# Fused attention and mixture-of-experts layer on eight cores: query blocks in another order, shorter lags, and two feed-forward items a tick in the last block

## The chip, the cores and the metric

The kernel runs on the eight NeuronCores of one Trainium2 chip, one batch element of 512 rows to each core, with no traffic between cores. The time is the device time of the slowest core in microseconds (us). Each core has TensorE (PE), VectorE (DVE), ScalarE (ACT), GpSimd (POOL) and SyncE (SP, which only starts transfers here); each runs its own list of instructions in order, and semaphores order them against each other.

## The reference, cut to what matters

```python
def attention(x):                       # 16 heads of 8 columns, 512 rows, causal
    s1, s2 = q @ k1.T * SCALE, q @ k2.T * SCALE          # masked above the diagonal
    attn = softmax(s1) - sigmoid(lambda_logit) * softmax(s2)
    attn = attn / max(sum(abs(attn)), 1e-6)
    return (attn @ v) @ Wo.T
def ffn(x):                             # 8 experts, the two best gates are kept, and a shared one
    scores = softmax(x @ gate_w.T); w, i = top_k(scores, 2)
    y = sum over e of comb[:, e] * ((silu(x @ w1[e]) * (x @ w3[e])) @ w2[e])
    return y + (silu(x @ sw1) * (x @ sw3)) @ sw2
x = x + layernorm(attention(layernorm(x)))
x = x + layernorm(ffn(layernorm(x)))
```

## The kernel before, in words

The 512 query rows of a core are four blocks of 128. A block's scores reach back over the rows before it, so a head of block 0 has 128 score columns, one of block 1 has 256, one of block 2 has 384 and one of block 3 has 512 (`span`, line 184). One head of one block is one tick of a software pipeline that all engines walk through: tick t starts head t % 16 of block t // 16, and there are 64 such ticks, then a tail (`TICKS`, line 177). Every engine has its own loop over the ticks, and its order inside a tick is written out by hand.

What happens to head u: TensorE makes two score regions in a ring of three banks S (`scores`, line 909), VectorE takes the negated row maxima (`row_max`, line 701), ScalarE the two exponentials with their sums (line 548). `LAG_C` ticks later GpSimd makes the coefficient from the sums (lines 489 and 490) and, for every second head of blocks 2 and 3, also combines the two exponentials (lines 498 and 500); `LAG_X` ticks after the exponential VectorE combines them for the other heads (line 821). `LAG_XT` ticks after it TensorE transposes the result (line 1005), one tick later ScalarE copies it to SBUF (line 579) and, in blocks 2 and 3, takes the absolute sum (line 585), and at `LAG_V` TensorE multiplies with the values, four heads together (line 1029). The last values of block b are at tick `last_values[b]`.

From there a block's own tail runs, one step here and one there, in ticks counted from `last_values` (the tables `HOPS` for TensorE, `STEPS` for VectorE, `STD_ATT`, `STD_X1`, `GATE_EXP` and others): copy of the output (osb, line 570), transposes (line 944), division, transpose, product with Wo (line 953), layernorm, residual (x1, line 751), layernorm (n2), its transpose (n2T, line 958), logits and the gate's routing steps (`route`).

The feed-forward part of a block is 13 items. An item is the w1 and w3 products of two chunks of hidden columns (line 985: four matmuls, of which the profile shows each as two rows, so eight), a tanh on ScalarE one tick later (line 564), and two products on VectorE (act, line 808, and gact, line 841). Then come the down products, three groups a block (line 1051), and for the last block nine small ones. `room(t)` (line 152) says how many items a tick takes: one during the attention, none from tick 64 until one tick past the last values, and two afterwards. A planner loop (lines 156 to 174) gives each item its tick, from `FFN_START` ticks after the block's last values. Items of the attention phase and its flush use the two banks H in turn, `bank_of[k] = k % HRING` (line 234), and item k waits until the gact of item k-2 is done (`waits_for`, line 978). Later items have four banks.

The q and k operands of blocks 1 to 3 are written to scratch in HBM and read back, in four groups of heads (line 914 waits for them at heads 0, 4, 8 and 12 of block 1); the weights come on the same queue. Matmuls on zeros keep TensorE busy at the start: twelve at first, two later, and two in each of the ticks 1 to `LAG_XT` - 1 (line 988).

Of the kernel before, what the change touches and what calls it, by code (L numbers as in the profile page):

```python
# [24 lines left out]
ALU, ACT, AX = mybir.AluOpType, mybir.ActivationFunctionType, mybir.AxisListType  # L25
P = 128
# [3 lines left out]
def build(T, D, H, E, HID, SH):  # L30
# [6 lines left out]
    NJ = T // P  # L37
# [3 lines left out]
    HEADS = NJ * H  # L41
    PARTS = 3
# [46 lines left out]
    LAG_C, LAG_X, LAG_XT, LAG_V = 2, 3, 5, 7  # L89
# [16 lines left out]
    HOPS = [HOPS_FIRST] * (NJ - 2) + [HOPS_NEXT, HOPS_LAST]  # L106
    STEPS = [STEPS_FIRST] * (NJ - 2) + [STEPS_NEXT, STEPS_LAST]
# [7 lines left out]
    FFN_START = (10, 10, 7, 7)  # L115
    STD_ATT = (6, 6, 5, 5)
    STD_X1 = (8, 8, 6, 6)
    OSB = (1, 1, 1, 1)
    GATE_EXP = (11, 11, 8, 8)
# [21 lines left out]
    NO_DOWN = [NO_DOWN_FIRST] * (NJ - 2) + [(0, 1, 2, 3, 4, 6, 7, 8)] * 2  # L141
# [10 lines left out]
    def room(t):  # L152

        return 1 if t < HEADS - EARLY else FLUSH_ROOM if HEADS <= t <= last_values[-1] + 1 else 2

# [28 lines left out]
    def span(t):  # L184

        return P * (t // H + 1)
# [55 lines left out]
    with ctx:  # L242
# [122 lines left out]
        def _(sp):  # L365
# [237 lines left out]
        def _(dve):  # L603
# [102 lines left out]
            for t in range(TICKS):  # L706
# [3 lines left out]
                def short_steps(p):  # L710
# [168 lines left out]
        def _(pe):  # L879
# [28 lines left out]
            for t in range(TICKS):  # L908
                def scores(f):
# [85 lines left out]
                if taken:  # L995
# [6 lines left out]
                    for w, u in enumerate(taken):  # L1002
                        for c in range(u // H + 1):
# [7 lines left out]
                if 0 <= u < HEADS and u % G == G - 1:  # L1011
                    grp = u // G
                    j, g = grp // NG, grp % NG
# [8 lines left out]
                    if g == 0 and j:  # L1022
                        pe.wait_ge(o_evac, j)
# [58 lines left out]
```

## Time and profile before

| | |
|---|---|
| median of 3 runs | 215.8 us (215.6 to 218.67) |
| the profiled execution's own time | 215.42 us |
| its span, slowest core (core 1) | 214.0 us |
| spans of the cores | 203.5 to 214.0 us |
| PE, DVE, ACT, POOL busy, core 1 | 85%, 75%, 62%, 48% |

The profile is of one execution. The span runs from a core's first to its last instruction; 1.4 us of the execution lie around it. Busy shares are means over stages with different limits, so the stages are read one by one. The granted clock is TensorE's, 1.00 for 2.4 GHz and 0.50 for 1.2 GHz.

### The profile page before, as it was taken

To read this page: it belongs to the slowest core of one execution; us is meant where nothing else is said; L and a number is where in the kernel's file an instruction comes from. 1 tells how busy PE (TensorE), PEld (TensorE's weight loads), DVE (VectorE), ACT (ScalarE), POOL (GpSimd) and SP (SyncE) were. 2 spreads that over 40 slices of the span, in tenths; PEclk is the share of its full clock that TensorE was granted. 3 is DMA by queue.
4 is the path that set the end of the run, shared out by engine and by line. 5 is a ranking of instruction groups with operands and counts; after the bars stand their busy time and mean duration, and the time that the engine had idled before them with its cause. 6 is when DMAs were issued, how large, how long until landed. Compare 5 with 4: busy or idle time off the path is not lost.

```text
span 214.0 us, 5436 instructions; the slowest of 8 cores (203.5 to 214.0 us)
## 1 busy us (share of the span) xinstructions
PE 180.9 (85%) x1400; PEld 141.1 (66%) x1400; DVE 159.7 (75%) x447; ACT 133.2 (62%) x444; POOL 102.9 (48%) x199
## 2 busy tenths in 40 slices
PE   6799977755589799899899698997986899999980
PEld 2354544433368488678487586686875799999980
DVE  2456999981877988789889989799985177587552
ACT  4158799783447665999998779997982222222200
POOL 6307005850484567657888878578862013212001
PEclk9979996585856969999999999999998898888886
DMA  3726679999100000000000000000000000000000
GB/s 111 259 79 170 147 169 197 294 206 217 23 0 0 3 2 0 6 0 3 2 2 3 0 14 6 0 3 0 3 3 12 3 0 3 0 2 2 15 0 12
DMA packets 8349, 10.54 MB, mean 49 GB/s; under 512 B 864, under 2 KB 7328, under 8 KB 8320
## 3 DMA queue, kind: packets, MB, share of 16 engines
q1 hardware_dynamic: 7904, 10.07, 18.7%
q8 instruction: 12, 0.20, 0.4%
q10 hardware_dynamic: 416, 0.14, 0.2%
q14 instruction: 17, 0.14, 0.2%
HBM read 8.76 MB, written 1.44 MB: 48 GB/s over the span
## 4 chain that ended last, share of the span: by engine, by line
PE 41%; issue 15%; DVE 10%; POOL 10%; SPq 9%; DMA 7%; ACT 4%; POOLq 1%; DVEq 1%; ACTq 0%
PE H L985 11%; PE S L985 6%; DMA k_stack<-k_parts 6%; SPq L393 5%; PE OB L1029 4%; PE OB L1051 4%; PE S L928 3%; PE XB L1005 3%; POOL rz L489 3%; PE S L1051 3%; DVE nm L701 2%; PE YB L1051 2%; ACT ex L548 2%; DMA xin<-x 2%; POOL yacc L513 2%
## 5 line engine op out<-in xcount | busy, mean ns | idle before, releaser
L548 ACT ACTIVATE ex<-S,nm 128x128 f32<-128x128 f32 (+3 forms) x128 | 67.5, 555 | 15.9 <-DVE nm L701 15.8
L701 DVE TENSOR_REDUCE nm<-S 128x1 f32<-128x384 f32 (+3 forms) x88 | 54.7, 634 | 11.3 <-PE S L931 11.1
L928 PE MATMUL S<-k_stack,q_stack 72*128 72x256 bf16 (+2 forms) x96 | 31.3, 363 | 15.8 <-ACT ex L548 8.7
L489 POOL TENSOR_TENSOR rz<-Z,minus_one 128x1 f32<-128x1 f32 x48 | 28.1, 585 | 23.0 <-ACT ex L548 22.7
L985 PE MATMUL H<-n2T,w1s 128*128 128x128 f32 x160 | 28.4, 304 | 3.1 <-DVE gact L841 2.6
L548 ACT ACTIVATION_READ_ACCUMULATOR ex<-S,nm 128x1 f32 x128 | 29.7, 232 | 0.0
L579 ACT COPY xT<-XB 128x512 f32<-128x512 f32 (+2 forms) x45 | 24.0, 534 | 7.8 <-PE XB L1005 7.7
L564 ACT ACTIVATE th<-H 128x256 f32<-128x256 f32 x40 | 15.9, 397 | 20.0 <-PE H L985 19.9
L985 PEld LDWEIGHTS H<-n2T,w1s 128*128 128x128 f32 x160 | 23.2, 209 | 6.5 <-issue 4.6
L1005 PE MATMUL XB<-ident,ex 128*128 128x128 f32 x148 | 26.4, 297 | 1.0 <-DVE ex L821 0.7
L928 PEld LDWEIGHTS S<-k_stack,q_stack 72*128 72x128 bf16 x96 | 9.6, 107 | 26.5 <-issue 25.4
L821 DVE SCALAR_TENSOR_TENSOR ex<-ex,negc 128x128 f32<-128x128 f32 (+3 forms) x49 | 25.7, 537 | 1.0 <-POOL negc L490 0.4
L985 PE MATMUL H<-n2T,w3s 128*128 128x128 f32 x160 | 26.3, 291 | 0.0
L931 PE MATMUL S<-maskb,identb 128*128 128x128 bf16 (+2 forms) x88 | 23.4, 265 | 0.0
L985 PEld LDWEIGHTS H<-n2T,w3s 128*128 128x128 f32 x160 | 23.1, 208 | 0.0
L490 POOL TENSOR_SCALAR negc<-Z,rz,nlam 128x1 f32<-128x1 f32 x48 | 18.8, 392 | 8.8 <-POOL rz L489 8.8
L1005 PEld LDWEIGHTS XB<-ident,ex 128*128 128x128 f32 x148 | 19.6, 155 | 2.9 <-issue 2.0
L808 DVE SCALAR_TENSOR_TENSOR act<-th,H 128x256 f32<-128x256 f32 x40 | 16.3, 411 | 3.6 <-ACT th L564 3.5
L585 ACT ACTIVATE ex<-ex 128x384 f32<-128x384 f32 (+1 forms) x30 | 18.4, 614 | 0.0
L500 POOL TENSOR_TENSOR ex<-scaled,ex 128x384 f32<-128x384 f32 (+1 forms) x15 | 17.0, 1133 | 2.2
L841 DVE TENSOR_TENSOR gact<-act,H 128x256 f32<-128x256 f32 x40 | 16.1, 414 | 1.4 <-DVE act L808 0.7
L1029 PE MATMUL OB<-xT,vpad 128*32 128x128 f32 x320 | 16.4, 311 | 0.0
(151 smaller groups left out, 299.3 us busy)
## 6 DMA issues: line engine op xcount, KB each, us to landing
k_stack<-k_parts SPq DMA_DIRECT2D x24, 96.0 KB
w1s<-w SPq DMA_DIRECT2D x1, 1408.0 KB, 9.4
w3s<-w SPq DMA_DIRECT2D x1, 1408.0 KB, 10.6
q_stack<-q_parts SPq DMA_DIRECT2D x4, 288.0 KB
w2s<-w_full SPq DMA_DIRECT2D x1, 1024.0 KB, 12.5
k_parts<-parts SPq DMA_DIRECT2D x6, 128.0 KB, 2.3
q_parts<-parts SPq DMA_DIRECT2D x3, 128.0 KB, 2.3
w2s<-w_rest SPq DMA_DIRECT2D x1, 384.0 KB, 14.5
```

What stands on the lines that cost most here:

```text
L489: then_wait(gp.tensor_tensor(rz[:, i:i + 1], Z[:, zb, 1, h:h + 1], minus_one[:, :], ALU.pow))
L490: gp.tensor_scalar(negc[:, i:i + 1], Z[:, zb, 0, h:h + 1], rz[:, i:i + 1], nlam[:, h:h + 1], ALU.mult, ALU.mult).then_inc(negc_ready, 1)
L548: ins = nc.scalar.activation(ex[:, u % EXR, m, 0:N], S[f % RING][:, c * N:(c + 1) * N], ACT.Exp, bias=nm[:, u % NMR, m:m + 1], scale=1.0, ...
L579: nc.scalar.copy(xT[:, grp % 2, u % G:u % G + w, 0:N], xt_banks[xt_bank[unit_of[u]]][:, 0:w * N].rearrange("p (w n) -> p w n", n=N)).then_ ...
L701: v.tensor_reduce(dst, src, AX.X, ALU.max, negate=True).then_inc(nm_ready, 1)
L821: v.scalar_tensor_tensor(out=ex[:, buf, 0, 0:N], in0=ex[:, buf, 1, 0:N], scalar=negc[:, u % 4:u % 4 + 1], in1=ex[:, buf, 0, 0:N], op0=ALU. ...
L928: mm(sbank[:, c * N:(c + 1) * N], stacks[0][:, h, j * P:(j + 1) * P], stacks[1 + m][:, h, 0:N], start=(c == 0), stop=False, skip_group_che ...
L931: mm(diagonal, identb[:, :], maskb[:, 0:w, :], start=False, stop=True, skip_group_check=True).then_inc(s_full, 1)
L985: last = mm(hb[:, col:col + P], ws[:, ITEM * i + c, :], n2T[:, b, :], start=True, stop=True)
L1005: last = tr(xt_banks[xt_bank[k]][:, col:col + P], ex[:, u % EXR, 0, c * P:(c + 1) * P], ident[:, :])
L1029: last = mm(OB[QUAD * i:QUAD * (i + 1), g * P:(g + 1) * P], vpad[:, c, G * g + i, :], xT[:, grp % 2, i, c * P:(c + 1) * P], start=(c == 0) ...
L1051: last = mm(products[:, i * D:(i + 1) * D], gact[0:rows, ch, :], w2s[0:rows, ch, :], start=(c == 0), stop=(c == len(groups[e]) - 1))
```

## The change

The blocks are done in the order 0, 3, 2, 1 (`ORDER`): wherever a size or a row position of a block is used, the position in time is looked up in that table first. The block in ticks 16 to 31 now has 512 score columns, that in ticks 32 to 47 has 384, and that in ticks 48 to 63 has 256. `LAG_C`, `LAG_X`, `LAG_XT` and `LAG_V` go from 2, 3, 5, 7 to 1, 2, 3, 5. All blocks but the last now use the tables `HOPS_NEXT` and `STEPS_NEXT`, with their shorter distances, and `FFN_START`, `STD_ATT`, `STD_X1`, `GATE_EXP` and `NO_DOWN` follow. `room` is one below tick 48 and two in ticks 48 to 63. With that the planner puts the 13 items of the first block at ticks 27 to 39 (32 to 44 before), those of the second at 43 to 51 (48 to 60), ten of the third at 59 to 63 (three at 61 to 63), and the other three at 70 and 71; the last block's start at 75 (77). Ticks 48 to 51 and 59 to 63 take two items.

```diff
+    ORDER = (0, 3, 2, 1)
-    LAG_C, LAG_X, LAG_XT, LAG_V = 2, 3, 5, 7
+    LAG_C, LAG_X, LAG_XT, LAG_V = 1, 2, 3, 5
-    HOPS = [HOPS_FIRST] * (NJ - 2) + [HOPS_NEXT, HOPS_LAST]
-    STEPS = [STEPS_FIRST] * (NJ - 2) + [STEPS_NEXT, STEPS_LAST]
+    HOPS = [HOPS_NEXT] * (NJ - 1) + [HOPS_LAST]
+    STEPS = [STEPS_NEXT] * (NJ - 1) + [STEPS_LAST]
-    FFN_START = (10, 10, 7, 7)
+    FFN_START = (7, 7, 7, 7)
...
     def room(t):
 
-        return 1 if t < HEADS - EARLY else FLUSH_ROOM if HEADS <= t <= last_values[-1] + 1 else 2
+        return 1 if t < HEADS - H else 2 if t < HEADS else FLUSH_ROOM if HEADS <= t <= last_values[-1] + 1 else 2
...
     def span(t):
 
-        return P * (t // H + 1)
+        return P * (ORDER[min(t // H, NJ - 1)] + 1)
...
-                            h, j = u % H, u // H
+                            h, j = u % H, ORDER[u // H]
...
-                        for c in range(u // H + 1):
+                        for c in range(ORDER[u // H] + 1):
```

TensorE's list at ticks 62 to 65, the end of the attention part, kernel before (XB and S: banks of the transposes; H: banks of the items; YB: bank of the tail and the down products):

```order
L985 MATMUL H<-n2T,w1s 128x128 [waits g_done]
L985 MATMUL H<-n2T,w1s 128x128
L985 MATMUL H<-n2T,w3s 128x128 x2
L1005 MATMUL XB<-ident,ex 128x128 [waits x_dve,xt_evac]
L1005 MATMUL XB<-ident,ex 128x128 x3
L1051 MATMUL YB<-w2s,gact 128x128 [waits y_used,g_done]
L1051 MATMUL YB<-w2s,gact 128x128 x8
L1005 MATMUL XB<-ident,ex 128x128 [waits x_pool,xt_evac]
```

The same list at ticks 62 to 64 after the change:

```order
L990 MATMUL H<-n2T,w1s 128x128 [waits g_done]
L990 MATMUL H<-n2T,w1s 128x128
L990 MATMUL H<-n2T,w3s 128x128 x2
L990 MATMUL H<-n2T,w1s 128x128 [waits g_done]
L990 MATMUL H<-n2T,w1s 128x128
L990 MATMUL H<-n2T,w3s 128x128 x2
L1010 MATMUL XB<-ident,ex 128x128 [waits x_dve,xt_evac]
L1010 MATMUL XB<-ident,ex 128x128 x3
L1057 MATMUL YB<-w2s,gact 128x128 [waits y_used,g_done]
L1057 MATMUL YB<-w2s,gact 128x128 x7
```

Two items now stand together, each with its wait for a gact of VectorE, where one stood.

VectorE's list in the same place, before: one act and one gact in a tick, with the combination of the exponentials (ex) between them.

```order
L701 TENSOR_REDUCE nm<-S 128x1 [waits s_full] x2
L808 SCALAR_TENSOR_TENSOR act<-th,H 128x256 [waits th_ready]
L821 SCALAR_TENSOR_TENSOR ex<-ex,negc 128x512 [waits negc_ready]
L841 TENSOR_TENSOR gact<-act,H 128x256 [waits dve_order,y_full]
L629 TENSOR_SCALAR yacc<-yacc,mv_out,rstd_out 128x128 [waits rs_out]
```

After: both acts, the combination, then both gacts.

```order
L706 TENSOR_REDUCE nm<-S 128x2 [waits s_full]
L694 TENSOR_TENSOR gtv<-gtv,cum 128x8 [waits dve_order]
L813 SCALAR_TENSOR_TENSOR act<-th,H 128x256 [waits th_ready] x2
L696 TENSOR_TENSOR comb<-gtv,sc 128x8 [waits dve_order]
L826 SCALAR_TENSOR_TENSOR ex<-ex,negc 128x256 [waits negc_ready]
L846 TENSOR_TENSOR gact<-act,H 128x256 [waits dve_order,y_full] x2
```

The gact that TensorE's next item waits for stands behind two acts and the combination.

TensorE's list after the change from the last block's transposes (osb) to its first item, ticks 69 to 75:

```order
L949 MATMUL YB<-ident,osb 128x128 x3
L1057 MATMUL OB<-w2s,gact 128x128 [waits o_evac,s_free,g_done]
L1057 MATMUL OB<-w2s,gact 128x128 x8
L990 MATMUL S<-n2T,w1s 128x128 [waits s_free]
L990 MATMUL S<-n2T,w1s 128x128
...
L958 MATMUL YB<-wp,onT 128x128 [waits y_used]
L1057 MATMUL S<-w2s,gact 128x128 [waits o_evac,s_free,g_done]
L1057 MATMUL S<-w2s,gact 128x128 x8
L963 MATMUL YB<-ident,n 128x128 [waits y_used,n2_ready]
L990 MATMUL H<-n2T,w1s 128x128 [waits y_used,g_done]
```

Between the two ends of that chain stand three items and two down products; before, ten items and two down products stood there.

## Rows read from the trace of the kernel before

**Rows 1.** The page: TensorE and ScalarE in 40 slices, granted clock, DMA share.
```profile
PE   6799977755589799899899698997986899999980
ACT  4158799783447665999998779997982222222200
PEclk9979996585856969999999999999998898888886
DMA  3726679999100000000000000000000000000000
```
**Rows 2.** Spans and granted clocks of cores.
```profile
core 0: 213.8 us, clock 0.851
core 1: 214.0 us, clock 0.874
core 4: 203.5 us, clock 0.921
```
**Rows 3.** Windows of core 1, by stage: busy, granted clock, DMA.
```profile
core 1: us, PE busy (x) PEld busy (x) DVE busy (x) ACT busy (x) POOL busy (x), PEclk, DMA share, GB/s
32.80:61.50 28.70, 18.41 (x127) 12.04 (x127) 21.27 (x52) 19.25 (x74) 14.91 (x31) 0.64 0.74 171
61.50:105.40 43.90, 40.33 (x345) 32.54 (x338) 37.04 (x100) 34.05 (x114) 27.92 (x53) 0.88 0.01 2
105.40:152.60 47.20, 42.39 (x388) 33.92 (x390) 43.13 (x102) 41.61 (x127) 37.34 (x64) 1.00 0.01 3
152.60:167.50 14.90, 12.07 (x146) 10.27 (x141) 9.83 (x30) 8.64 (x25) 6.92 (x14) 0.89 0.02 7
167.50:184.00 16.50, 15.81 (x124) 15.56 (x125) 10.18 (x31) 4.38 (x11) 2.39 (x6) 0.89 0.01 2
184.00:212.00 28.00, 24.08 (x176) 23.39 (x174) 17.38 (x59) 5.38 (x15) 4.21 (x10) 0.81 0.01 4
```
**Rows 4.** The chain that ended last, core 1: its longest wait for a transfer.
```profile
38.57 11.96 DMA k_stack<-k_parts
```
**Rows 5.** Core 0: keep-up matmuls, the block in ticks 16 to 31.
```profile
23.53 1.91 PE L992 MATMUL XB<-zeros 128*128 128x512 bf16 x4
38.10:61.40 23.30, 19.06 (x130) 12.23 (x127) 20.94 (x52) 19.12 (x74) 14.77 (x31) 0.65 0.51 123
```
**Rows 6.** Timeline of ScalarE, core 1, one tick of block 3.
```profile
131.05 0.70 ACT L548 ACTIVATE ex<-S,nm 128x512 f32<-128x512 f32 x1
...
131.71 0.40 ACT L564 ACTIVATE th<-H 128x256 f32<-128x256 f32 x1
131.98 0.61 ACT L579 COPY xT<-XB 128x512 f32<-128x512 f32 x1
132.44 0.68 ACT L585 ACTIVATE ex<-ex 128x512 f32<-128x512 f32 x1
...
133.73 0.73 ACT L548 ACTIVATE ex<-S,nm 128x512 f32<-128x512 f32 x1
```
**Rows 7.** Timeline of ScalarE, core 1, two ticks of block 1.
```profile
36.90 0.63 ACT L548 ACTIVATE ex<-S,nm 128x256 f32<-128x256 f32 x1
...
39.56 0.49 ACT L548 ACTIVATE ex<-S,nm 128x256 f32<-128x256 f32 x1
```
**Rows 8.** Timeline, core 1: down product in block 3, and the last item of all.
```profile
123.56 2.39 PE L1051 MATMUL YB<-w2s,gact 128*128 128x128 f32 x16
...
203.91 0.71 PE L985 MATMUL H<-n2T,w3s 128*128 128x128 f32 x4
...
204.72 0.38 ACT L564 ACTIVATE th<-H 128x256 f32<-128x256 f32 x1 [1.48 <-PE H L985]
205.20 0.42 DVE L808 SCALAR_TENSOR_TENSOR act<-th,H 128x256 f32<-128x256 f32 x1 [0.51 <-ACT th L564]
205.79 0.42 DVE L841 TENSOR_TENSOR gact<-act,H 128x256 f32<-128x256 f32 x1 [0.17 <-DVE act L808]
```
**Rows 9.** The last block's chain, core 1, from output copy to n2T.
```profile
167.46 0.59 ACT L570 COPY osb<-OB 128x512 f32<-128x512 f32 x1 [3.41 <-PE OB L1029]
168.19 0.63 PE L944 MATMUL YB<-ident,osb 128*128 128x128 f32 x4 [0.82 <-ACT osb L570]
172.34 0.39 PE L953 MATMUL YB<-wp,onT 128*128 128x128 f32 x2
177.14 0.19 POOL L454 TENSOR_SCALAR ve_x<-mv_x 128x1 f32<-128x1 f32 x1 [2.21 <-DVE mv_x L626]
178.13 0.64 DVE L629 TENSOR_SCALAR n<-x,mv_x,rstd_x 128x128 f32<-128x128 f32 x1
181.22 0.31 PE L958 MATMUL YB<-ident,n 128*128 128x128 f32 x1
183.75 0.71 PE L985 MATMUL H<-n2T,w1s 128*128 128x128 f32 x4
```

More of the change, by code:

```diff
@@ L113, in build @@
         steps.update({k: divmod(tick * POSITIONS + position + k, POSITIONS) for k in range(ROUTE_STEPS)})
-    FFN_START = (10, 10, 7, 7)
-    STD_ATT = (6, 6, 5, 5)
-    STD_X1 = (8, 8, 6, 6)
+    FFN_START = (7, 7, 7, 7)
+    STD_ATT = (5, 5, 5, 5)
+    STD_X1 = (6, 6, 6, 6)
     OSB = (1, 1, 1, 1)
-    GATE_EXP = (11, 11, 8, 8)
+    GATE_EXP = (8, 8, 8, 8)
     STD_OUT = 5
@@ L140, in build @@
     NO_DOWN_FIRST = (0, 1, 2, 3, 4, 5, 7, 8, 9, 10)
-    NO_DOWN = [NO_DOWN_FIRST] * (NJ - 2) + [(0, 1, 2, 3, 4, 6, 7, 8)] * 2
+    NO_DOWN = [(0, 1, 2, 3, 4, 6, 7, 8)] * NJ
     VPAD_TICK, W3_AFTER = 1, 2
@@ L192, in build @@
         both = [(t, 0), (t, 1), (t + 1, 0), (t + 1, 1)]
-        fit = max(1, 512 // (P * (t // H + 1)))
+        fit = max(1, 512 // span(t))
         fit = 4 if fit >= 4 else 2 if fit >= 2 else 1
@@ L213, in abs_on_act @@
     def abs_on_act(t):
-        return t // H >= 2 and t < HEADS - ABS_LAST and (ABS_2 if t // H == 2 else ABS_3)[t % 4] == 1
-    x_on_pool = [u // H >= 2 and u < HEADS - POOL_LAST and (POOL_2 if u // H == 2 else POOL_3)[u % 4] == 1 for u in range(HEADS)]
+        size = ORDER[min(t // H, NJ - 1)]
+        return size >= 2 and t < HEADS - ABS_LAST and (ABS_2 if size == 2 else ABS_3)[t % 4] == 1
+    x_on_pool = [size >= 2 and u < HEADS - POOL_LAST and (POOL_2 if size == 2 else POOL_3)[u % 4] == 1
+                 for u in range(HEADS) for size in [ORDER[u // H]]]
     XT_RING = 3
@@ L420, in _ @@
                 sp.wait_ge(out_ready, b + 1)
-                sp.dma_start(out[b * P:(b + 1) * P, :], yacc[:, b, :]).then_inc(out_stored, 16)
+                sp.dma_start(out[ORDER[b] * P:(ORDER[b] + 1) * P, :], yacc[:, b, :]).then_inc(out_stored, 16)
             sp.wait_ge(out_stored, 16 * NJ)
@@ L750, in short_steps @@
                         dve.wait_ge(y_used, y_number["wo", b] + 1)
-                        mark["x1"] = note(v.tensor_tensor(x1[:, b, :], aon[:, :], xin[:, b, :], ALU.add))
+                        mark["x1"] = note(v.tensor_tensor(x1[:, b, :], aon[:, :], xin[:, ORDER[b], :], ALU.add))
                     b = due("x1_stats", t, p)
@@ L1012, in _ @@
                     grp = u // G
-                    j, g = grp // NG, grp % NG
+                    slot, g = grp // NG, grp % NG
+                    j = ORDER[slot]
                     order = [(c, i) for c in range(j + 1) for i in range(G)]
@@ L1021, in _ @@
                         pe.wait_ge(rest_ready, 2)
-                    if g == 0 and j:
-                        pe.wait_ge(o_evac, j)
+                    if g == 0 and slot:
+                        pe.wait_ge(o_evac, slot)
                     if grp < HEADS // G - 1:
```

## Prediction

> **What bounds the kernel now.** I read the page's slices first, then the spans of the cores, then windows by stage, then the timeline inside ticks. The slices [rows 1] show three regimes. Up to about a quarter of the span DMA is nearly full, and after that it is nothing. In the middle TensorE and ScalarE stand at nine tenths. In the last fifth TensorE is at nine and ScalarE at two: that is feed-forward work alone. The windows [rows 3] put numbers to it on core 1. Block 1 takes 28.7 us with every engine partly idle. Block 2 takes 43.9 and block 3, from its first exponential to its last, 47.2, with VectorE, TensorE and ScalarE at 91, 90 and 88%. From the last exponential to the output copy 14.9 us pass (the flush). The next 16.5 belong to leftover items of block 2, which cover the tail of block 3, and the last 28.0 to block 3's own feed-forward part. In block 1 the end is set by a transfer on core 1 [rows 4], but core 0 comes to block 1 at 38.1, 5 us later, and does it in 23.3 us [rows 5], so both leave it at about 61.5. The stall on core 1 is waiting that core 0 has elsewhere. As the slowest core counts, removing that stall is worth nothing by itself. I therefore make the sum on core 0's entry into tick 16, with core 1's rows for the rest.
>
> **The change part by part.**
>
> Start. The keep-up matmuls of ticks 3 and 4 go: four took 1.91 us on core 0 at the half clock, and TensorE was the engine that others waited for there [rows 5]. Tick 16 comes at 38.1 - 1.9 = 36.2. Bounds: 36.2 and 38.1.
>
> Ticks 16 to 31, now 512 columns. In such a tick ScalarE has no gap: two exponentials, tanh, copy, absolute sum, 131.05 to 133.73 = 2.68 us [rows 6]. Block 3 took 47.2 for 15 ticks [rows 3], 3.15 each, so 50.3 for 16. Now it carries 5 items instead of 16: 11 x 0.27 (start of tanh to start of copy [rows 6]) = 3.0 less. The three down products in it go: one occupies TensorE for 2.39 us [rows 8], about half of it beside other engines' work; I take 1.4 each, 4.2 in all. In the first four ticks ScalarE copies 128-column heads and takes no absolute sum, in place of 384 columns: some 0.7 less each, an estimate from the 512-column copy and sum (0.46 and 0.63 from start to start), so 2.8. That makes 40.3. Its transfers should no longer show: the last group is at hand by 50.6 (38.57 + 11.96 [rows 4]), and tick 28 would be reached at 36.2 + 12 x 2.5 = 66. Bounds: 37 (every tick at ScalarE's pace: 5 x 2.68, 7 x 2.41, 4 x 1.7 are 37.1) and 45 (see the slower rival).
>
> Ticks 32 to 47, now alone with 384 columns after a 512 block. Block 2 took 43.9 with the same 13 items [rows 3]. One more down product falls in: +1.4. The leftovers of the block ahead are 512 columns with absolute sums instead of 256 without: +0.87 in four ticks, +3.5. But the granted clock was 0.88 in that stretch and would be up already, since the 512-column block loads TensorE more: I take 4.0 back, from bounds 0 and 6 (0.12 of 43.9 us is 5.3 in all). Sum 44.8.
>
> Ticks 48 to 63, now 256 columns, from the first to the last exponential. A pair of ticks took 39.56 - 36.90 = 2.66 us in block 1 [rows 7], so 1.33 a tick: 15 x 1.33 = 20.0. Here two items a tick meet two banks. The next tick's first item waits for the gact of this tick's first, which stands on VectorE behind the act of the second and the combination. From the last rows of an item to the end of its gact are 203.91 + 0.71 = 204.62 to 206.21 = 1.6 us with nothing between [rows 8]; with the combination of 0.4 in the gap of 0.17 between act and gact it is 1.8, and 0.1 to TensorE. Two items take TensorE 1.8 us. The loop is 3.7 us a tick, 2.3 more than 1.33, and it closes seven times (ticks 48 to 51 and 59 to 63): 16.2. The end tick of the first run costs 1.4 more and the entry of the second 1.4. Four down products at about 1.1 are 4.4 and the tail and routing steps 3.1, both estimates from what block 3's ticks are over 2.68. Sum 46.5. Bounds: 40 (items at their TensorE time, all else hidden) and 52.
>
> Flush. From the last exponential to the output copy it was 14.9. Two ticks of lag less and half the columns: the last items 1.9 + 1.0, two acts, combination and gacts 2.2, transposes 0.7, copy 0.7, the last values 0.9 (16 rows instead of 32), and hand-overs 0.6: 8.0. Bounds 6.5 and 10.
>
> Tail of the last block, output copy to its first item. Before: 167.46 to 183.75 = 16.3, covered by ten items. Now three items and two down products stand there. 0.73 to the transposes [rows 9], 0.5 for them, 2.0 for a down product and 2.7 for the three items, at which the product with Wo starts (6.1 us in). From Wo to n it was 178.13 - 172.34 = 5.8, with about 1.2 of waiting behind other work, so 4.6; then 0.45 to the transpose, 0.4 copy, 0.6 to the first item: 12.2. TensorE idles here for about 3 us, as the second down product ends at 8.5. Bounds 11 and 15.
>
> Rest. 183.75 to the last store at 211.6 is 27.9; one down product of 18 rows leaves it (2.4 at the 0.81 clock): 25.4. Then 2.2 to the end of the span.
>
> Sum: 36.2 + 40.3 + 44.8 + 46.5 + 8.0 + 12.2 + 25.4 + 2.2 = 215.6 us of span, against 214.0. With the 1.4 us that the profiled execution has around its span it is 217.0, against its own 215.42, +0.7%. The median before, 215.8, is 0.4 above that execution, which I leave within the rounding. The moved items gain little: seven leave a stretch where each costs 0.9 to 1.06 us and come to one where each costs about 1.15, and what the flush gives back the loops take.
>
> The granted clock was 0.81 in the last 28 us on core 1 [rows 3], and core 4, which had 0.92 on the mean, ended 10.5 us earlier [rows 2]. The Trainium skill ("TensorE: Matmul & The Clock Gate", Part 1) states that a peak-current limiter takes a whole die to 13/16 of the clock once three of its cores run dense matmuls. The figure of 0.81 agrees, but that the whole die falls does not fit cores with 0.92. By the rule the shorter dense stretch would still be slowed, which the 25.4 taken from the slowed rows already holds.
>
> **The rivals.**
>
> Faster: the attention part runs at its engines' paces. For it speaks that ScalarE's 2.68 us tick was reached without a gap, and that the clock was low in the first third. Then the stages are 38, 40.5 and 41 instead of 40.3, 44.8 and 46.5, and the time is 217.0 - 12.1 = 204.9. Against it: block 3 took 3.15 a tick at the full clock.
>
> Slower: the combination of a head and its transposes are now one tick apart, where they were two. TensorE's transposes stand ahead of the next scores, and VectorE's row maximum of these scores stands ahead of the next combination. On each head that VectorE combines this closes a loop: row maximum 0.6, act 0.33, combination 0.74, eight transposes 0.9, scores 0.44, hand-overs 0.2, that is 3.2 us against ScalarE's 2.68. It decides from the point where two such ticks take longer than 2 x 2.68, that is when VectorE has a tail or routing step in them. At 0.5 us on 16 heads it is 8 us: 225.0. With it goes a half clock after TensorE's idle stretch ahead of the last items, 2 to 3 us. Against it: every second head is GpSimd's and outside the loop.
>
> The change may also do less than it says: two items a tick fall in only 9 of 16 ticks, because the middle ones have no item ready. That is in the sum already.
>
> **How the numbers follow.** The forecast of the sum (time within about 4 us of 217) has 0.38, the faster rival 0.30, the slower one 0.32. A measurement of this kernel can tell about 2% from no change, 211.5 to 220.1 us. So: faster 0.30, within 0.38, slower 0.32. The range reaches from the faster rival's 205 to a little past the slower one's, 226. The likeliest case alone spans 212 to 220.
>
> **What would show it.** Right: no wait for k_stack in the chain on core 1; exponentials of ticks 59 to 62 about 3.7 us apart, TensorE waiting for gact in them; about 8 us from the last exponential to the output copy; some 12 us from there to the last block's first item, with an idle TensorE of about 3 us. Wrong: ticks 48 to 51 at 3 us or less (loop not closed), or 512-column ticks without items well over 2.7 us with TensorE waiting for VectorE's combination (the slower rival), or a granted clock that stays at 0.5 in ticks 16 to 31.

## The result, and the profile after

The changed kernel takes 242.1 us (median of 4 runs, 240.2 to 242.6; two more took 243.1 and 243.3), where the kernel before took 215.7 beside it (median of 4). The ratio is 1.124, 95% interval 1.111 to 1.138. The executions of a kernel fall into faster ones and ones some per cent slower, with a lower granted clock on some cores: the medians below hold all of them, the ratios compare the faster ones alone. The forecast was 217.0, no measurable change, with a range to 226: the time lies 16 us above its end.

The same slices as in [rows 1], now of core 5, TensorE, ScalarE, granted clock and DMA:

```profile
PE   6899984898779999997999897988676779699991
ACT  3365545879988994988896836475534211023110
PEclk9975555555777888888888888888899958668886
DMA  4756789960000000000000000000000000000000
```

In the last third of [rows 1] TensorE stood mostly at eight and nine; now it has sixes and sevens in the 29th to 33rd slice (168 to 198 us, the end of the last block, the flush and the tail). The clock reads 0.5 in seven slices in a row, and then 0.7 and 0.8, not 0.9 and more, for the rest of the attention part. The spans and mean clocks of three cores, as in [rows 2]:

```profile
core 0: 230.3 us, clock 0.877
...
core 4: 240.3 us, clock 0.757
core 5: 240.5 us, clock 0.760
```

Two different losses are to be kept apart here. Core 0 never had a clock of 0.81, and is already 14.7 us over the sum of the prediction (215.6). Core 5, one of the two slowest, ended 10.2 us after it. The windows of core 0 by stage answer to [rows 3] and [rows 5]: ticks 16 to 31, 32 to 47, first to last exponential of the last block, flush, tail, and the rest to the last store.

```profile
core 0: us, PE busy (x) PEld busy (x) DVE busy (x) ACT busy (x) POOL busy (x), PEclk, DMA share, GB/s
39.50:82.60 43.10, 35.41 (x247) 21.54 (x248) 33.41 (x78) 38.44 (x111) 29.91 (x48) 0.75 0.34 70
82.60:127.50 44.90, 41.30 (x398) 33.62 (x396) 37.28 (x96) 38.65 (x131) 31.94 (x58) 0.96 0.01 2
127.50:176.80 49.30, 36.93 (x328) 30.80 (x326) 35.17 (x97) 26.94 (x96) 24.09 (x53) 0.93 0.02 4
176.80:190.40 13.60, 9.36 (x92) 8.06 (x92) 8.61 (x22) 4.35 (x12) 1.80 (x4) 1.00 0.00 1
190.40:203.30 12.90, 8.20 (x68) 7.73 (x69) 5.79 (x18) 1.74 (x4) 3.27 (x8) 1.00 0.01 2
203.30:228.00 24.70, 20.55 (x158) 19.69 (x158) 15.85 (x57) 5.38 (x15) 2.47 (x7) 0.93 0.01 4
```

Against the terms of the sum, with core 5 beside core 0:

| term | predicted | core 0 | over | core 5 | over |
|---|---|---|---|---|---|
| start to tick 16 | 36.2 | 39.5 | +3.3 | 42.1 | +5.9 |
| ticks 16 to 31 | 40.3 | 43.1 | +2.8 | 43.6 | +3.3 |
| ticks 32 to 47 | 44.8 | 44.9 | +0.1 | 47.7 | +2.9 |
| last block, 15 ticks | 46.5 | 49.3 | +2.8 | 48.5 | +2.0 |
| flush | 8.0 | 13.6 | +5.6 | 14.1 | +6.1 |
| tail | 12.2 | 12.9 | +0.7 | 14.8 | +2.6 |
| rest and end | 27.6 | 27.0 | -0.6 | 29.8 | +2.2 |
| sum | 215.6 | 230.3 | +14.7 | 240.5 | +24.9 |

In the third window no engine is full: TensorE is busy 75%, VectorE 71%, ScalarE 55%. That is a stage made of waits. The longest stands at ticks 49 to 51. The timeline of core 0 there, kernel after:

```profile
131.45 0.68 PE L990 MATMUL H<-n2T,w1s 128*128 128x128 f32 x4 [2.17 <-DVE gact L846]
...
134.93 4.38 PE L1057 MATMUL YB<-w2s,gact 128*128 128x128 f32 x16
134.94 0.74 DVE L846 TENSOR_TENSOR gact<-act,H 128x256 f32<-128x256 f32 x2
...
139.10 0.62 PE L933 MATMUL S<-k_stack,q_stack 72*128 72x256 bf16 x2
...
139.55 0.56 DVE L870 TENSOR_TENSOR yexp<-YB,comb 128x384 f32<-128x384 f32 x1 [3.87 <-PE YB L1057]
139.67 0.61 PE L990 MATMUL H<-n2T,w1s 128*128 128x128 f32 x4
...
140.79 0.68 DVE L706 TENSOR_REDUCE nm<-S 128x2 f32<-128x512 f32 x1
140.82 0.38 ACT L569 ACTIVATE th<-H 128x256 f32<-128x256 f32 x1 [5.35 <-PE H L990]
...
141.46 0.49 PE L1010 MATMUL XB<-ident,ex 128*128 128x128 f32 x3
...
142.04 0.48 ACT L584 COPY xT<-XB 128x384 f32<-128x384 f32 x1
...
142.41 0.53 ACT L590 ACTIVATE ex<-ex 128x384 f32<-128x384 f32 x1
...
142.93 0.46 ACT L553 ACTIVATE ex<-S,nm 128x256 f32<-128x256 f32 x1
...
143.49 0.68 PE L990 MATMUL H<-n2T,w1s 128*128 128x128 f32 x4 [1.22 <-DVE gact L846]
```

TensorE waits 2.17 us for a gact, its clock is at 0.50 from 132.8 to 139.6 us, and the down product takes 4.38 us, where it took 2.39 [rows 8]. 8.5 us pass between the exponentials of ticks 50 and 51. VectorE, in order, waits 3.87 us for the down product, with yexp (what it makes of the product) at the head of its list and the next row maximum behind it. That is the longest wait, but not what sets the tick. The row maximum ends at 141.47, and the exponential begins only at 142.93: on ScalarE it stands behind the tanh of two items, the copy of the transposes and an absolute sum, and those wait for TensorE. The chain that ended last has these pieces on the same core, all from TensorE's own list:

```profile
133.56 1.44 PE OB L1035 x24
135.00 4.31 PE YB L1057 x16
139.31 0.41 PE S L933 x2
...
139.83 1.80 PE H L990 x16
```

So the down product at the half clock, the scores and the pair of items stand one behind the other; from the items the chain goes over tanh, act and gact to the next pair at 143.49. The flush on the same core, with the starts of the pairs of ticks 59 to 61 ahead of it:

```profile
165.63 0.68 PE L990 MATMUL H<-n2T,w1s 128*128 128x128 f32 x4 [0.32 <-DVE n2T L771]
...
169.72 0.68 PE L990 MATMUL H<-n2T,w1s 128*128 128x128 f32 x4 [1.60 <-DVE gact L846]
...
174.44 0.68 PE L990 MATMUL H<-n2T,w1s 128*128 128x128 f32 x4 [1.25 <-DVE gact L846]
...
175.85 0.61 PE L990 MATMUL H<-n2T,w3s 128*128 128x128 f32 x4
...
176.84 0.47 ACT L553 ACTIVATE ex<-S,nm 128x256 f32<-128x256 f32 x1
...
178.41 0.68 PE L990 MATMUL H<-n2T,w1s 128*128 128x128 f32 x4 [1.95 <-DVE gact L846]
...
180.71 2.34 PE L1057 MATMUL YB<-w2s,gact 128*128 128x128 f32 x16
...
182.88 0.61 PE L990 MATMUL H<-n2T,w1s 128*128 128x128 f32 x4
...
190.41 0.59 ACT L575 COPY osb<-OB 128x512 f32<-128x512 f32 x1 [0.97 <-PE OB L1035]
```

When ScalarE begins the last head, TensorE has just ended the items of tick 61. The pairs of ticks 62 and 63 and a down product still lie ahead, all inside the flush.

### The profile page after: what moved, and what is told of

The parts are those of the page before. It is cut to its first block, busy times and chain, and to the rows that moved or that the text cites. A ratio compares the mean times of both kernels' runs of the same rounds, so it can differ in the third digit from the quotient of the medians.

```text
span 240.5 us, 5438 instructions; the slowest of 8 cores (230.3 to 240.5 us)
## 1 busy us (share of the span) xinstructions
PE 202.0 (84%) x1396; PEld 152.7 (63%) x1396; DVE 158.6 (66%) x444; ACT 137.3 (57%) x448; POOL 102.2 (43%) x201
## 4 chain that ended last, share of the span: by engine, by line
PE 62%; DVE 13%; issue 12%; ACT 7%; POOL 2%; DMA 1%; DVEq 1%; POOLq 0%; ACTq 0%
PE H L990 19%; PE YB L1057 7%; PE S L927 6%; PE S L933 6%; PE XB L1010 5%; PE OB L1035 5%; PE S L936 3%; ACT ex L553 3%; PE S L990 3%; PE OB L1057 3%; DVE nm L706 2%; DVE ex L826 2%; DVE gact L846 2%; DMA xin<-x 1%; PE S L1057 1%
## 5 line engine op out<-in xcount | busy, mean ns | idle before, releaser
L706 DVE TENSOR_REDUCE nm<-S 128x1 f32<-128x512 f32 (+3 forms) x88 | 54.8, 634 | 20.4 <-PE S L936 20.2
L933 PE MATMUL S<-k_stack,q_stack 72*128 72x512 bf16 (+2 forms) x96 | 35.3, 400 | 10.6 <-ACT ex L553 10.0
L990 PE MATMUL H<-n2T,w1s 128*128 128x128 f32 x176 | 33.0, 317 | 9.8 <-DVE gact L846 8.5
L990 PEld LDWEIGHTS H<-n2T,w1s 128*128 128x128 f32 x176 | 27.0, 220 | 14.7 <-issue 13.7
L1010 PE MATMUL XB<-ident,ex 128*128 128x128 f32 x160 | 32.5, 329 | 3.2 <-DVE ex L826 2.3
L584 ACT COPY xT<-XB 128x512 f32<-128x512 f32 (+2 forms) x48 | 25.0, 522 | 16.1 <-PE XB L1010 15.6
L990 PE MATMUL H<-n2T,w3s 128*128 128x128 f32 x176 | 31.0, 306 | 0.0
L1010 PEld LDWEIGHTS XB<-ident,ex 128*128 128x128 f32 x160 | 23.1, 170 | 8.8 <-issue 8.5
L990 PEld LDWEIGHTS H<-n2T,w3s 128*128 128x128 f32 x176 | 27.3, 222 | 0.0
L505 POOL TENSOR_TENSOR ex<-scaled,ex 128x512 f32<-128x512 f32 (+1 forms) x16 | 20.0, 1249 | 2.4
L1057 PE MATMUL YB<-w2s,gact 128*128 128x128 f32 (+2 forms) x120 | 18.5, 312 | 1.0 <-DVE aon L634 1.0
L590 ACT ACTIVATE ex<-ex 128x512 f32<-128x512 f32 (+1 forms) x32 | 19.2, 600 | 0.0
L1057 PEld LDWEIGHTS YB<-w2s,gact 128*128 128x128 f32 (+2 forms) x120 | 16.6, 217 | 2.7 <-issue 1.7
## 6 DMA issues: line engine op xcount, KB each, us to landing
w3s<-w SPq DMA_DIRECT2D x1, 1408.0 KB, 10.7
w2s<-w_full SPq DMA_DIRECT2D x1, 1024.0 KB, 13.5
```

The lines of the kernel that those rows point to most:

```text
L505: gp.tensor_tensor(ex[:, buf, 0, 0:N], scaled[:, 0:N], ex[:, buf, 0, 0:N], ALU.add).then_inc(x_pool, 1)
L584: nc.scalar.copy(xT[:, grp % 2, u % G:u % G + w, 0:N], xt_banks[xt_bank[unit_of[u]]][:, 0:w * N].rearrange("p (w n) -> p w n", n=N)).then_ ...
L590: nc.scalar.activation(X, X, ACT.Abs, accum_out=sab[:, (u // H) % 2, u % H:u % H + 1]).then_inc(abs_ready, 1)
L706: v.tensor_reduce(dst, src, AX.X, ALU.max, negate=True).then_inc(nm_ready, 1)
L933: mm(sbank[:, c * N:(c + 1) * N], stacks[0][:, h, j * P:(j + 1) * P], stacks[1 + m][:, h, 0:N], start=(c == 0), stop=False, skip_group_che ...
L990: last = mm(hb[:, col:col + P], ws[:, ITEM * i + c, :], n2T[:, b, :], start=True, stop=True)
```

## The experiments

All times are medians of the slowest core, each beside runs of the kernel before on the same chip. In the tables of stages each number is the median over the eight cores of the profiled execution, from the start times of the first exponential, of those of ticks 16, 32, 48 and 63, of the last osb copy, of the last block's first item, and of the last instruction. The first four kernels are the changed kernel with one part undone at a time, or two:

```diff
 a_room1       return 1 if t < HEADS else FLUSH_ROOM if ...        one item a tick again
 a_order0123   ORDER = (0, 1, 2, 3)
 a_lags_old    LAG_C, LAG_X, LAG_XT, LAG_V = 2, 3, 5, 7
 a_only_order  one item a tick and the old lags: order and tables remain
```

> The changed kernel with one item a tick again in the last block (new order and short lags kept). Theory R (pairs of items in one tick are the cost: TensorE waits for VectorE's gact, and VectorE, stopped behind a down product, waits for TensorE): the stretch of the last attention block, 49.3 us from first to last exponential, falls to some 35, the flush from 13.6 to under 10, and eight items move to the end at about 1.0 us each: total 242 - 14 - 4 + 8 = about 232. Theory O (the order of the blocks is the cost) and theory L (the short lags are the cost): the pairs are filled time, so nothing or a loss, 240 to 246.

> The changed kernel with the blocks in the order 0, 1, 2, 3 (short lags and two items a tick in the last block kept). Theory O: the attention part gets back what it lost and the time falls to 216 to 222. Theory R: the pairs now stand in the block of 512 columns, with the same waits, so 236 to 244. Theory L: 236 to 244 too.

> The changed kernel with the lags of before, 2, 3, 5 and 7 ticks (new order and two items a tick kept). Theory L: the loop from a combination to the transposes opens, the ticks of the blocks with 512 and 384 columns lose 0.3 to 0.5 us each, and the time falls by over 8 us to 234 or less. Theories O and R: two ticks of flush more, 242 to 248.

> The new order alone, with the tail tables that it comes with: lags of before and one item a tick. Theory O: still slow, 235 or more. Theory R: about 225 to 232, since the pairs are gone and only moved work is left. Theory L: 216 to 225.

| kernel | us | ticks 0 to 15 | 16 to 31 | 32 to 47 | 48 to 63 | flush | tail | rest |
|---|---|---|---|---|---|---|---|---|
| before | 217.5 | 20.6 | 23.3 | 42.7 | 47.1 | 14.9 | 15.4 | 28.4 |
| after | 242.1 | 24.7 | 43.5 | 44.9 | 50.3 | 13.6 | 12.9 | 27.0 |
| a_room1 | 229.7 | 24.8 | 44.1 | 48.6 | 37.9 | 9.4 | 15.4 | 29.2 |
| a_order0123 | 237.7 | 19.6 | 29.3 | 43.3 | 65.2 | 14.7 | 12.9 | 27.0 |
| a_lags_old | 239.6 | 24.0 | 40.3 | 45.4 | 46.7 | 14.5 | 15.1 | 30.0 |
| a_only_order | 228.3 | 23.6 | 40.1 | 44.2 | 37.6 | 12.0 | 17.0 | 28.4 |

The 217.5 was measured beside these four (215.4 to 220.2), the 242.1 is from the first measurement. One item a tick gives back 12 us, near the 232 us forecast for it: 12.4 in the last block, 4.2 in the flush, less 4.7 for the items that then stand in the tail and the rest. The stage of ticks 32 to 47 in a_room1 is longer since all eight cores had 0.81 in it. With the old order the pairs fall beside 512 columns, and those 15 ticks take 65.2 (ratio 1.098 [1.088, 1.107]). The old lags change 2.5 us, within the spread of these runs. What remains with order and tables alone is 5% over before by the medians, and 3.4% by its one faster execution (223.97).

Then the parts alone on the kernel before:

```diff
 b_tables        HOPS_NEXT, STEPS_NEXT, FFN_START 7, STD_ATT 5, ... for all blocks
 b_order_oldtab  ORDER = (0, 3, 2, 1) only
 b_lags          LAG_C, LAG_X, LAG_XT, LAG_V = 1, 2, 3, 5 only
 b_lags_tables   both of the above without the order
```

> The tail tables alone: the kernel before with HOPS_NEXT, STEPS_NEXT and the earlier FFN_START for all blocks; order 0, 1, 2, 3, lags and items as before. Theory OL (the new order costs about 11 us, because the items are put beside the small heads, which have no room on VectorE, while the block of 512 columns runs with few items): 214 to 219, no loss. Rival T (the tables cost what the run of order with tables lost): 224 or more.

> The new order alone with the tail tables of before, lags and items as before. Theory OL: 226 to 231, as with the new tables. Rival T: 216 to 220.

> The short lags alone in the kernel before (tables, order and items as before). If the loop from combination to transposes costs: 219 to 224 in spite of two ticks of flush less. If not: 211 to 216.

> Short lags with the new tables, order and items as before. If lags and tables are both harmless: 210 to 216, and this is the version to carry on with. If the loop costs: 219 to 224.

| kernel | us (before 215.9) | ratio, interval | ticks 0 to 15 | 16 to 31 | 32 to 47 | 48 to 63 | flush |
|---|---|---|---|---|---|---|---|
| b_tables | 217.4 | 1.010 [1.000, 1.020] | 20.5 | 28.1 | 42.3 | 45.9 | 13.5 |
| b_order_oldtab | 223.3 | 1.015 by its lowest run | 24.9 | 37.1 | 42.9 | 38.5 | 11.6 |
| b_lags | 211.8 | 0.977 [0.969, 0.986] | 19.3 | 27.3 | 41.8 | 46.8 | 10.7 |
| b_lags_tables | 215.9 | 0.988 [0.983, 0.993] | 20.2 | 29.6 | 43.3 | 45.0 | 11.0 |

The short lags alone are the one part that gains, and that kernel is faster than both. The flush falls by 4.2 and the first stage by 1.3, while ticks 16 to 31 rise by 4.0. The tables cost about 1%, at the edge of the noise. The order costs 1.5% by its lowest run (218.7) and 3.4% by the median of its four (up to 228.6), between the two forecasts made for it.

The next four ask for causes inside the pair ticks and inside the 256-column block, for the clock, and for one more order. In c_gates VectorE does each item's gact directly behind its act in the last block. c_noitems is a_only_order with no item at all in ticks 48 to 63; they are made up after the flush.

```diff
 c_gates      for bi in ...: (act)
 +                if HEADS - H <= t <= last_values[-1]:
 +                    gate(bi)
 c_noitems    return 1 if t < HEADS - H else 0 if t < HEADS else FLUSH_ROOM if ...
 e_keep       (on b_lags) pe: if LAG_XT <= t <= 18: two mm(YB, zeros, zeros)
 e_0132       (on b_lags) ORDER = (0, 1, 3, 2)
```

> The changed kernel with each gact of an item directly behind its act on VectorE in the last block (ahead of the second act and the combination). Theory R1 (the pair's cost is the loop item, tanh, both acts, combination, gact, next item): the next item's wait nearly goes, 0.7 us or more less in each of seven ticks and in the flush, last block 50.3 to 45, total 242 to 234 to 237. Theory R2 (the cost sits in the down products in these ticks, behind which VectorE stands, and in the half clock): less than 3 us gained.

> The new order with the new tables, lags of before, and no feed-forward item in ticks 48 to 63; the items move to the end. Theory S (beside the heads of 256 columns an item is not hidden: VectorE and TensorE have no room, so it costs there about what it costs at the end, 1.0 us): the last block's 15 ticks fall from 37.6 to 22 to 25 us, tail and rest grow by as much, total 226 to 231, within 2% of the new order alone (228). Rival H (the items are hidden there, and the new order loses elsewhere): the 15 ticks stay above 30 us and the total rises over 235.

> The kernel before with short lags, and two matmuls on zeros in each of ticks 3 to 18 as well. Theory C (the half clock in the first 60 us is due to little TensorE work, and costs time in the first block): the clock stays at 1.00 through ticks 3 to 18 on most cores and the first block falls from 19.3 to 15 to 17 us; what is gained goes into the wait for the transfers, so the total is 209 to 213. Rival: the clock falls all the same, the 16 us of matmuls on zeros at the half clock are added to the first block, and the total is 216 or more.

> Order 0, 1, 3, 2 with short lags, tables and items of before. The block of 256 columns stays in the stretch of the transfers, without items. Theory S: near short lags alone (211.8), 209 to 215, as items still stand beside 512 and 384 columns. Theory O (any other order loses): 218 or more.

c_gates took 236.1 us (231.8 to 237.2), 6 less than after. The last block on core 0 went from the 49.3 above to this window, with the same work in it:

```profile
127.67:173.20 45.53, 35.63 (x329) 30.35 (x326) 35.53 (x97) 27.12 (x97) 24.47 (x53) 0.96 0.01 4
```

The exponentials of ticks 50 and 51 came 5.7 us apart there, against 8.5, but the down product among them ran at the full clock (2.44 us for 4.38), so not all of that is the place of the gact. By medians the last block fell from 50.3 to 45.9, 4.4 of the 12.4 that the pairs cost, and the flush rose to 14.6. All of the gain is in the first run of pairs. Ticks 48 to 51, from exponential to exponential, took these times:

| kernel | cores at 0.81 there | the others |
|---|---|---|
| after | 17.0 (cores 4 and 5) | 19.3 to 21.0, with 6.8 to 10.3 us at 0.50 |
| c_gates | 15.4 (cores 2 and 3) | 14.4 to 16.7 |
| a_room1 | 11.4 (all eight) | |

At the same clock of 0.81 the pairs cost 5.6 us in these ticks, and the place of the gact is 1.6 of it; the half clock adds 2.3 to 4.0 on the six cores that fell to it. In ticks 59 to 62 the early gact gave nothing: 15.4 us by medians, against 14.8 in after and 11.0 in a_room1.

c_noitems took 232.7 us (229.7 to 236.9). Without items the 15 ticks still took 31.5, 2.1 a tick, where I had forecast 22 to 25 in all; the total stayed under the 235 of the rival, so neither forecast held. The same window on its core 0:

```profile
126.50:157.81 31.31, 22.95 (x191) 16.01 (x189) 25.59 (x66) 23.10 (x86) 20.88 (x45) 0.77 0.02 4
```

VectorE is busy 82% with the act of one item (of tick 47) in it. The first three ticks, in which the 384-column heads are combined, transposed and copied, took 3.6, 2.7 and 2.4 us; ticks 55, 59 and 60, which hold tail steps, 2.7 to 2.9. The clock of 0.77 is also part of this: TensorE was at 0.50 from 133.4 to 143.7 and again from 153.9. a_only_order has 13 items and three down products in ticks 48 to 63, and with them the 15 ticks took 6.1 more (37.6 - 31.5). Moved to the end they added 16.1 to the rest (44.5 against 28.4) and took 2.6 and 2.2 from flush and tail. So the items are a part of what makes the 256-column block slow in last place, and not all; how much of the 31.5 is the half clock was not separated.

e_keep took 219.2 us, ratio 1.027 [1.012, 1.041]. It raised the clock and gained nothing: the first stage took 19.4 to 22.6 us on the four cores that never had 0.81, where 15 to 17 had been forecast and b_lags has 19.3. Windows of core 2, 20 to 40 us, first e_keep and then b_lags:

```profile
20.00:40.00 20.00, 19.32 (x113) 10.32 (x111) 14.61 (x54) 14.35 (x70) 2.84 (x6) 0.91 0.89 214
```

```profile
20.00:40.00 20.00, 19.40 (x78) 10.55 (x78) 14.24 (x52) 13.68 (x69) 2.48 (x5) 0.50 0.86 176
```

At 0.91 TensorE is as busy as at 0.50, with the added matmuls in place of the time that the clock gave. On cores 0, 1, 6 and 7 of this execution 0.81 began at 13.6 us, and they ended at 218 to 221, the other four at 205 to 210. e_0132, the 384-column block last, took 214.0 us, 0.987 [0.977, 0.996], against 0.977 for b_lags: that swap costs about 1%.

What was still open was where in the order 0, 3, 2, 1 the cost sits. The last three kernels hold the short lags, the old tables and one item a tick, and turn the order alone.

> Kernel before with lags 1, 2, 3, 5 and the order 0, 3, 2, 1 (tables and one item a tick as before). Theory P: the order costs by what stands second, since the ticks 9 to 15 slow down when 512-column heads are prepared in them (stage to tick 16 about 24 us against 19.3 with the short lags alone) and the rest of the shift of work is even; then 217 us. Theory L: it costs by what stands last, since the 256-column block then carries the items, the tail steps of the block ahead and its leftovers; then about 218 us too. This run is the base of the other two: anything between 215 and 221 fits both.

> The same with the order 0, 3, 1, 2: 512 columns second as in the run before, 256 third, 384 last. Theory P: as 0, 3, 2, 1, within 2 us. Theory L: the 256-column block is still in the part with items, but the flush and the last block are those of 384 columns; if only the last place counts it falls to 214 or less.

> The same with the order 0, 2, 1, 3: 384 columns second, 256 third, 512 last. Theory P: the stage to tick 16 lies near 22 us and the time at 213 to 215. Theory L: as with the short lags alone, 212. If the cost is that a 256-column block stands anywhere else than beside the transfers, this run is at 216 or more, and the stage with 256 columns takes 36 us or more against 27 in second place.

| order | us (before) | ratio | ticks 0 to 15 | 16 to 31 | 32 to 47 | 48 to 63 | flush | tail |
|---|---|---|---|---|---|---|---|---|
| 0, 1, 2, 3 (b_lags) | 211.8 (215.9) | 0.977 | 19.3 | 27.3 | 41.8 | 46.8 | 10.7 | 15.5 |
| 0, 1, 3, 2 (e_0132) | 214.0 (215.9) | 0.987 | 20.3 | 27.0 | 47.1 | 42.8 | 9.1 | 15.4 |
| 0, 2, 1, 3 (f_0213) | 221.8 (211.2) | 1.030 by its lowest run | 24.5 | 35.2 | 38.0 | 48.5 | 11.0 | 15.5 |
| 0, 3, 1, 2 (f_0312) | 221.6 (211.2) | 1.035 [1.017, 1.053] | 24.6 | 40.6 | 38.5 | 43.9 | 9.2 | 15.4 |
| 0, 3, 2, 1 (f_0321) | 223.4 (211.2) | 1.058 [1.050, 1.066] | 23.5 | 40.6 | 42.5 | 39.5 | 9.9 | 17.8 |

(The f kernels ran on another chip, on which the kernel before takes 211.2, so ratios compare, not total times. Where the work is the same the stages agree: the 512-column block in last place took 46.8 to 47.5 us on the four cores of f_0213 that never had 0.81, and 46.8 in b_lags. The profiled executions of f_0213 and f_0312 had 0.81 on four cores each, which makes their medians of ticks 32 to 47 and 48 to 63 about 1.3 us longer.)

Neither the last place nor the 512-column block decides: theory L fails with f_0312 and theory P with f_0213, and f_0321 itself lies above the 215 to 221 that both had allowed. With the short lags every order that has the 256-column block anywhere but second is 3 to 6% slower than before, and those that keep it second are 1 to 2% faster. The table can be read by columns. Every block is faster in second place, where two items and no down product run beside it, against 13 items and three down products in third; moving a block from third to second saves 6.6 us for 384 columns (41.8 to 35.2) and 6.5 for 512 (47.1 to 40.6), but 256 columns lose 10.7 from second to third (27.3 to 38.0). That is 4 us. The other 4 to 5 us are in ticks 0 to 15, which hold only 128-column heads. Two timelines show most of it, the scores of the first wider heads at ticks 13 and 15 on core 3, first b_lags:

```profile
34.62 0.58 PE L928 MATMUL S<-k_stack,q_stack 72*128 72x256 bf16 x2 [0.17 <-ACT ex L548]
...
36.29 0.59 PE L928 MATMUL S<-k_stack,q_stack 72*128 72x256 bf16 x2 [0.45 <-ACT ex L548]
```

and then f_0213:

```profile
35.62 0.48 PE L933 MATMUL S<-k_stack,q_stack 72*128 72x384 bf16 x1 [2.02 <-ACT ex L553]
...
38.66 0.48 PE L933 MATMUL S<-k_stack,q_stack 72*128 72x384 bf16 x1 [1.44 <-ACT ex L553]
```

A head of 256 columns takes one bank of the ring of three (two regions of 256), a head of 384 or 512 takes two, one for each region. So TensorE waits for an exponential of a head that is still in the ring, and ticks 13 and 15 take 2.34 us instead of 0.94. These two hold 2.8 of the 4.7 us between the two cores; another 1.5 is in tick 5 (3.86 against 2.35), ahead of any wider head, and was not followed. The waits come while the clock is at 0.50. In b_lags it first rises again between 40 and 49 us on the eight cores, in f_0321 between 56 and 61, in f_0213 between 54 and 76. The windows of 256 columns second (b_lags) and third (f_0213), both core 3:

```profile
36.23:63.31 27.08, 23.16 (x148) 16.35 (x149) 23.65 (x61) 20.84 (x77) 16.53 (x36) 0.64 0.65 148
```

```profile
75.65:111.40 35.75, 31.26 (x308) 26.53 (x308) 32.92 (x90) 26.98 (x100) 21.25 (x44) 1.00 0.01 3
```

In third place the block has the full clock and no transfers, and still takes 8.7 us longer: VectorE goes from 61 to 90 instructions and is busy 92%. It combines every 256-column head itself, while GpSimd has half of the wider ones, and the items' acts and gacts and the routing steps come on top. Which of these weighs most was not tested in third place. Last, the order 0, 3, 2, 1 has 2.4 us more in the tail. Its first down product there, at the half clock (170.3 to 177.1 us on core 0), is

```profile
172.89 4.22 PE L1057 MATMUL OB<-w2s,gact 128*128 128x128 f32 x16
```

1.8 us more than at the full clock [rows 8].

## Why the prediction was wrong, by its own steps

Three steps of the sum failed on every core: the start counted the wide heads at nothing ahead of tick 16, the last block counted a down product as TensorE time alone and its bare ticks too short, and the flush counted one pair of items where two and a down product lay. A fourth, the clock of 0.81 counted for the last 28 us alone, failed on cores 4 and 5.

**Start, 36.2 for 39.5.** The step that failed is the one that only took keep-up matmuls away. The scores of ticks 16 and 17 are made before tick 16, and there a wide head takes two of three banks. The diff has it in one line (`fit`, the number of regions that go into one bank), and I read that line for the ticks of the wide block alone. By medians the first stage is 19.3 us with the short lags and the old order (19.6 in a_order0123), 1.3 less than before, and 24.7 in the changed kernel. No transfer row showed in the chain of core 1 after but the first load of x, so that the stall [rows 4] goes held; nothing was gained by it, as forecast. Slips of 0.1 in the sum (50.53 written as 50.6, seven times 2.3 as 16.2, 27.9 less 2.4 as 25.4) decide nothing.

**Ticks 16 to 31, 40.3 for 43.1.** The steady tick was right: 2.41 to 2.42 us for a 512-column tick without an item, in after, f_0321 and, with the old lags, b_order_oldtab, the value I took from ScalarE. What is over the sum is in single ticks, 3.9 at tick 21 (osb of the block ahead at the half clock) and 3.8 and 4.0 at 25 and 28. The half clock lasted to 58 us on core 0, which I had named as a sign of being wrong.

**Ticks 32 to 47, 44.8 for 44.9.** The total held; its parts (down product, leftovers, the clock's gain) were not measured one by one.

**Ticks 48 to 63, 46.5 for 49.3.** The loop of items and gact exists: the pairs of ticks 49 to 51 began 3.8 and 3.9 us apart on TensorE (139.67, 143.49, 147.39), each time after 1.22 us of waiting for a gact, against the 3.7 of the sum. In the sign I named, ticks 59 to 62, the number came out by luck. The exponentials were 3.6 us apart on the mean (3.60, 2.45, 4.35, 3.97), but ScalarE runs ahead there, and the first of these intervals (162.47 to 166.07) was nearly over when TensorE began its first pair at 165.63; the pairs themselves began 4.1, 4.7, 4.0 and 4.5 us apart, and with the gact directly behind its act (c_gates) these ticks were no shorter. Two terms beside the loop failed. I priced a down product at 1.1 us, as TensorE time beside other work. In ticks 49 to 51 it stood in TensorE's list ahead of the next scores, at the half clock, and the three ticks took 17.0 us together, against 3.7 a tick. And 1.33 us for a bare 256-column tick came from two ticks beside transfers [rows 7], before any leftover or tail step; c_noitems has 2.1. The errors cancelled in part. On core 0 c_noitems took 31.3 where the sum has 23.1 for the bare ticks with their tail and routing steps, and items and down products came to 18.0 (49.3 - 31.3) where it has 23.4.

**Flush, 8.0 for 13.6.** The step failed that had one pair of items left after the last exponential. ScalarE's exponentials run ahead of the rest of TensorE's ticks, whose scores are made first: the last exponential began at 176.84, when TensorE's last item of tick 61 ended (175.85 + 0.61), and the flush held two pair ticks and a down product of 2.34 us. One item a tick made it 9.4.

**Tail and rest** came within 0.7 and 0.6 us on core 0. TensorE idled 4.7 us in the tail (12.9 - 8.2), about 3 forecast. For the rest this is luck: the 25.4 was taken from rows at 0.81, and core 0 had none of it. On core 5, which had it, tail and rest were 2.6 and 2.2 over.

**The clock.** I took 0.81 as something of the last 28 us, because there [rows 3] had it. On cores 4 and 5 it came at 14 us and, but for stretches at 0.50, lasted until 173 us; it came back at about 205 us for the rest. The 10.2 us between core 5 and core 0 are not all its cost. By stage they are 2.6 in ticks 0 to 15, 0.5, 2.8 and -0.9 in the three blocks, 0.5 in the flush, 1.9 in the tail and 2.8 in the rest. Cores 6 and 7, of the same die and without 0.81, began their last exponential at 182.3 and 181.4, cores 5 and 4 at 181.8 and 180.1: what 0.81 cost in the attention part, the others lost at the half clock in ticks 48 to 51 (134.5 to 144.8 us on core 6). The difference came behind it, where cores 6 and 7 took 53 to 54 us, and 5 and 4 took 58.7 and 60.2. The two last windows of core 5:

```profile
196.00:210.70 14.70, 11.28 (x68) 10.58 (x68) 5.86 (x18) 1.71 (x4) 3.13 (x8) 0.70 0.01 2
210.70:240.50 29.80, 23.48 (x158) 22.64 (x158) 15.95 (x57) 5.39 (x15) 2.58 (x7) 0.75 0.02 5
```

The Trainium skill ("TensorE: Matmul & The Clock Gate", Part 1) gives a limiter of 13/16 that takes a die once three of its cores are dense. The figure agrees; that a whole die goes does not fit cores 6 and 7, which stayed at 0.86 on the mean beside 4 and 5 at 0.76. What selects the cores, and why it begins so early, stays open. Even without it the change is a loss: its fastest core ended at 230.3, the fastest before at 203.5 [rows 2].

**The rivals.** The slower rival, a one-tick loop of combination and transposes, would have put 512-column ticks above ScalarE's pace. They stayed at 2.42, with an item at 2.68 in two of them, ScalarE's own pace, and the short lags alone gained 2.3%; that rival fell. The side on which the kernel came out was right for it, its mechanism was not. In the new order the short lags give nothing and may cost (1.015 by the lowest run without them, 1.058 with them, on two chips; a_lags_old is 2.5 us faster than after). The reason may be that the flush they shorten is already short (11.6 to 9.9) and the wide copies and sums begin two ticks earlier at the half clock (37.1 to 40.6). That was read from the stages and not tested by itself. The faster rival, each engine at its own pace, was far off: the pairs and the order both added waits.

Put together: short lags -2.3% in the old order; the order with them +5.8% over before; new tables nothing visible on top of it (a_room1, 229.7 against 217.5, is 1.056 by medians); pairs of items another 12 us. The range failed because it was drawn from the rivals, 205 to 226, while the stages went over together. All their upper ends added (38.1, 45, 48.8, 52, 10, 15 and 27.6) are 236.5 us of span, above core 0's 230.3 and still under core 5's 240.5; start and flush lay beyond their own ends on both.

## What to carry to other kernels

Before two units of work are put into one step, write down the order of the engine that makes them, and ask what stands ahead of the work that feeds the next step: here a down product (4.4 us at the half clock) and a pair of items stood in TensorE's list between a head's transposes and the next, and a tick took 8.5 us. The longest wait in a timeline need not set the pace: VectorE's 3.87 us stood beside the chain, and only the chain showed it. When stages are reordered, price each at its new place with its new neighbours (ring slots per head, leftovers, tail steps, items, clock). A stage measured between two events of an engine that runs ahead holds the lag of the others too.

## What the runs showed of the hardware

- 0.81 of the clock came in pairs of cores (0 and 1, 2 and 3, 4 and 5, 6 and 7), one or two pairs at a time, or on all eight (a_room1). It began at about 14 us and ended within 172.9 to 174.6 us in six kernels of different content (after, a_room1, c_gates, e_keep, f_0213, f_0312), with stretches at 0.50 between, and in other profiles came only at the end (from 172 us on cores 0 and 1 of b_lags, from 173 to 174 us on four cores of before). In all six executions of the changed kernel some core had a mean clock of 0.80 or less, and in 15 of the 28 of the kernel before that ran beside the experiments.
- The cores with the early 0.81 ended 5 us later than the other two of their die in after (240.4 against 235.4), 8 to 15 us later in e_keep and 2 to 5 us later in f_0213.
- TensorE was busy 97% of 20 us at a granted clock of 0.50 (b_lags above). Two matmuls of 512 columns more in each tick brought it to 0.91 at the same busy share, and the kernel was not faster.
- A wait of 2.17 us on TensorE in the middle of the kernel was followed 1.4 us after its end by 7 us at 0.50 on core 0 (132.8 to 139.6), in which a down product took 4.38 us instead of 2.34. Waits of 1.95 and 2.30 us in the flush of the same core (before 178.41 and 188.14) were not: the clock stayed at 1.00 until 204.4. The wait alone does not tell when the clock falls.
